# A recurrence layer: exp arguments by clipping one difference, the first norm on ScalarE, the sums of past and present on GpSimd

**Trace summary.** How to read it: one execution, slowest core, us unless ns; L and a number is a source line. 1 busy time by engine, 2 the same in 40 slices (tenths; PEclk the granted TensorE clock), 3 DMA queues, 4 the chain that set the end, 5 groups by cost and what they waited for, 6 DMA issues and landing times. The chain is left out here.

```text
span 953.1 us, 17855 instructions
## 1 busy us (share of the span) xinstructions
PE 747.2 (78%) x5888; PEld 532.6 (56%) x5888; DVE 732.6 (77%) x1973; ACT 479.1 (50%) x923; POOL 410.9 (43%) x431
## 2 busy tenths in 40 slices
PE   3487888998837578887577778776589999999993
PEld 1265666666626467776244445454456666666662
DVE  4575888777736988878689999999757887778872
ACT  4243655554533244442244333554477767776771
POOL 7442656554643622322323234332354555455452
PEclk8798999999967799988788877988789999999997
DMA  5414333221040000000000000000000000000003
GB/s 143 91 37 79 69 71 70 57 55 32 6 126 1 0 1 1 0 0 1 1 1 0 0 0 0 0 0 1 0 1 1 1 1 1 0 0 0 1 1 88
DMA packets 31635, 22.41 MB, mean 24 GB/s; under 512 B 6302, under 2 KB 30540, under 8 KB 31564
## 3 DMA queue, kind: packets, MB, share of 16 engines
q1 hardware_dynamic: 31564, 21.50, 10.5%
HBM read 6.41 MB, written 2.10 MB: 9 GB/s over the span
## 5 line engine op out<-in xcount | busy, mean ns | idle before, releaser
L1286 POOL TENSOR_TENSOR re_weighed_low<-re_weighed,re_weighed_high 128x512 fp32r<-128x512 f32 x64 | 86.0, 1343 | 110.5 <-ACT re_weighed_high L1346 108.8
L583 DVE TENSOR_REDUCE at_neg_max<-bank 128x4 f32<-128x512 f32 x128 | 86.1, 686 | 54.4 <-PE bank L454 53.4
L268 POOL TENSOR_SCALAR_AFFINE_SELECT at_probs<-at_probs 128x512 f32<-128x512 f32 x128 | 81.0, 635 | 102.9 <-ACT at_probs L363 101.8
L1479 DVE TENSOR_TENSOR re_weighed<-re_hidden,bank 128x512 f32<-128x512 f32 x120 | 81.5, 684 | 56.6 <-ACT re_hidden L1334 43.6
L363 ACT ACTIVATE at_probs<-bank 128x512 f32<-128x512 f32 x128 | 75.8, 596 | 91.8 <-PE bank L480 91.6
L1334 ACT ACTIVATE re_hidden<-bank,b 128x512 f32<-128x512 f32 x128 | 87.5, 684 | 31.8 <-PE bank L861 30.4
L1346 ACT ACTIVATE re_weighed_high<-re_weighed 128x512 fp32r<-128x512 f32 x120 | 75.4, 628 | 30.2 <-DVE re_weighed L1479 29.3
L1417 PE MATMUL bank<-re_weighed_high,re_high_w 128*128 128x512 f32 x128 | 72.9, 569 | 2.9 <-DVE re_weighed_low L1286 2.4
L859 PE MATMUL bank<-rer_x_high,high_w 128*128 128x512 f32 x128 | 55.1, 430 | 7.9 <-PEq L1716 7.9
L449 PE MATMUL bank<-at_mask,ident_bf 128*128 128x512 bf16 x128 | 51.3, 401 | 12.2 <-DVE at_neg_max L583 8.3
L480 PE MATMUL bank<-at_q_rows,at_k_rows 128*128 128x128 bf16 x512 | 49.7, 222 | 6.5 <-DMA at_q_rows<-at_max_partsT 5.6
(11 more groups left out here) (315 smaller groups left out, 2096.7 us busy)
## 6 DMA issues: line engine op xcount, KB each, us to landing
at_q_rows<-at_q SPq DMA_DIRECT2D x48, 128.0 KB
at_k_rows<-at_k SPq DMA_DIRECT2D x48, 128.0 KB
out<-x_tokens SPq DMA_DIRECT2D x1, 2048.0 KB, 8.7
w<-in_L_ffn_eW SPq DMA_DIRECT2D x2, 960.0 KB
at_q_rows<-at_max_partsT SPq DMA_DIRECT2D x48, 8.0 KB, 2.3
x_tokens<-in_L_attn_x SPq DMA_DIRECT2D x1, 256.0 KB, 2.8
gate<-in_L_ffn_experts_gate SPq DMA_DIRECT2D x1, 256.0 KB, 9.2
up<-in_L_ffn_experts_up SPq DMA_DIRECT2D x1, 256.0 KB, 10.1
```

The source lines that it names most:

```text
L268: pool.affine_select(out=slot, in_=slot, compare_op=ALU.is_ge, fill=0.0, base=0, pattern=[[0, GROUP], [1, P]], channel_multiplier=-1)\
L583: dve.tensor_reduce(neg_max[:, t, g * GROUP:(g + 1) * GROUP], score_bank[u % 2][:, :].rearrange("p (j k) -> p j k", k=P), AX.X, ALU.max, n ...
L1286: engine.tensor_tensor(weighed_low[:, s, :], source[:, i % HIDDEN, :], weighed_high[:, s, :].bitcast(FP32), ALU.subtract).then_inc(done, 1)
L1479: dve.tensor_tensor(weighed[:, i % HIDDEN, :], hidden[:, i % HIDDEN, :], coef_bank[(p + i) % 2][:, :], ALU.mult).then_inc(weighed_done, 1)
```

**Timings so far.**

- time, median of 3 runs: 956.75 us (955.86 to 959.07)
- the profiled execution's own time: 954.96 us
- its span, first to last instruction: 953.1 us
- mean granted TensorE clock: 0.901
- busy: TensorE, VectorE, ScalarE, GpSimd: 747.2, 732.6, 479.1, 410.9 us
- the recurrence layer in the span: about 455 to 690 us

**Computes.**

```python
w = -jnp.exp(w)
def step(carry, kv_t):
    aa, bb, pp = carry
    kt, vt = kv_t
    ww = u + kt
    p = jnp.maximum(pp, ww)
    e1 = jnp.exp(pp - p)
    e2 = jnp.exp(ww - p)
    y = (e1 * aa + e2 * vt) / (e1 * bb + e2)
    ww2 = pp + w
    p2 = jnp.maximum(ww2, kt)
    e1b = jnp.exp(ww2 - p2)
    e2b = jnp.exp(kt - p2)
    return ((e1b * aa + e2b * vt, e1b * bb + e2b, p2), y)
...
rwkv = sr * wkv(time_decay, time_first, k, v)
x = x + jnp.einsum('btd,cd->btc', rwkv, Wo)
# then a norm, a feed-forward block with a squared ReLU and a sigmoid gate, and a second residual
```

**Patch.**

- The four arguments of the exponentials of a sequence were made from a maximum of their own (`now_max`) and both ends of the `top` scan. Now one difference diff = k - top is taken, and each argument is diff plus a vector over the channels, clipped at 0 from below or from above: ScalarE's `exp` takes the ones clipped from below with scale -1. Two of the clips stand before the mix of the feed-forward block on VectorE, two behind it; two of the exponentials move into the middle of ScalarE's squares.
- The first norm is applied by ScalarE (`NormOnAct`, which was there already: x * rstd + shift, with one tiny operation more on VectorE and one on GpSimd) and no longer by VectorE; in a round it stands between the application of the output norm and the move of the transposed tokens `xn2T`.
- The sums of past and present (`sum_1`, `sum_v`) are done by GpSimd, right behind the products that they follow.
- The hardware loops of the recurrence layer are written out on all four engines.
- A few semaphores are merged, in the attention layer too (left out below).

```diff
@@ -1010,6 +1007,7 @@
                         if not last and i == 3:
                             r.exponents(act, b + 1)
                         if last and i == 2:
+                            next_front.apply_x(act, 0)
                             next_front.scale_xs(act, 0, first=True)
                         if last and i == 3:
                             act.wait_ge(next_front.weights_loaded, next_front.weights_count)
@@ -1149,7 +1147,6 @@
                         if last and i == 0:
                             next_front.second_variance(dve, 0)
                         if last and i == 1:
-                            next_front.apply_x(dve, 0)
                             next_front.take_moments(dve, 1)
                         if next_last and i == 4:
                             next_front.take_moments(dve, 0)
@@ -1562,13 +1559,13 @@
 
         self.bank, self.x, self.ident, self.minus_half, self.w = bank, x, ident, minus_half, w
         self.weights_loaded, self.weights_count = weights_loaded, weights_count
-        self.norm = Norm(sb, sem, "norm", minus_half, x_loaded)
+        self.xs_done = sem("xs_done")
+        self.norm = NormOnAct(sb, sem, "norm", minus_half, x_loaded, self.xs_done)
         self.xs = sb("xs", [P, SEQS * TILES, C])
         self.var_2 = sb("var_2", [P, TILES])
         self.rstd_2 = sb("rstd_2", [P, TILES])
         self.xhat = sb("xhat", [P, TILES, C])
         self.xnT = sb("xnT", [C, 1 + TOK])
-        self.xs_done = sem("xs_done")
         self.var_2_done = sem("var_2_done")
         self.rstd_2_done = sem("rstd_2_done")
         self.xhat_done = sem("xhat_done")
@@ -1584,15 +1581,15 @@
 
     def second_variance(self, dve, b):
         var_2, rstd, done = self.var_2, self.norm.rstd, self.var_2_done
-        dve.wait_ge(self.norm.rstd_done, b + 1)
+        dve.wait_ge(self.norm.rstd_done, 2 * b + 1)
         dve.tensor_tensor(var_2[:, :], rstd[:, :], rstd[:, :], ALU.mult).then_inc(done, 1)
         dve.wait_ge(done, 3 * b + 1)
         dve.tensor_tensor(var_2[:, :], var_2[:, :], self.norm.moments[:, :, 1], ALU.mult).then_inc(done, 1)
         dve.wait_ge(done, 3 * b + 2)
         dve.tensor_scalar(var_2[:, :], var_2[:, :], EPS, None, ALU.add).then_inc(done, 1)
 
-    def apply_x(self, dve, b):
-        self.norm.apply(dve, b, self.tile(self.xs, b), self.tile(self.x, b), self.xs_done)
+    def apply_x(self, act, b):
+        self.norm.apply(act, b, self.tile(self.xs, b), self.tile(self.x, b))
 
 
     def second_power(self, pool, b, first=False):
...
@@ -1722,9 +1721,15 @@
                     pool.wait_ge(scans, 3 * b + 1)
                     pool.tensor_tensor(past_1[:, :], exps[:, 2, :], denom[:, 0:TOK], ALU.mult)\
                         .then_inc(past_done, 1)
+                    pool.wait_ge(exps_done, 4 * b + 4)
+                    pool.wait_ge(past_done, 2 * b + 1)
+                    pool.tensor_tensor(sum_1[:, :], past_1[:, :], exps[:, 3, :], ALU.add).then_inc(sums_done, 1)
                     pool.wait_ge(scans, 3 * b + 3)
                     pool.tensor_tensor(past_v[:, :], exps[:, 2, :], numer[:, 0:TOK], ALU.mult)\
                         .then_inc(past_done, 1)
+                    pool.wait_ge(now_v_done, b + 1)
+                    pool.wait_ge(past_done, 2 * b + 2)
+                    pool.tensor_tensor(sum_v[:, :], past_v[:, :], now_v[:, :], ALU.add).then_inc(sums_done, 1)
 
                 def add(b):
                     pool.wait_ge(yn_done, 4 * b + 4)
@@ -1750,7 +1755,7 @@
                 past(0)
                 norm_x.take_power(pool, 2)
                 body(0, start=True)
-                with pool.Fori(1, SEQS - 3) as b:
+                for b in range(1, SEQS - 3):
                     body(b)
                 body(SEQS - 3, after=2)
                 body(SEQS - 2, after=1)
@@ -1766,8 +1771,9 @@
                     act.activation(tanh_r[:, :], r_bank[:, :], ACT.Tanh, scale=0.5).then_inc(tanh_done, 1)
 
                 def exponent(b, n):
-                    act.wait_ge(args_done, 5 * b + 2 + n)
-                    act.activation(exps[:, n, :], args[:, n, :], ACT.Exp).then_inc(exps_done, 1)
+                    act.wait_ge(args_done, 4 * b + n + 1)
+                    act.activation(exps[:, n, :], args[:, n, :], ACT.Exp, scale=(-1.0, 1.0)[n % 2])\
+                       .then_inc(exps_done, 1)
 
                 def move_x2T(b):
                     act.wait_ge(x2T_moved, b + 1)
@@ -1776,6 +1782,8 @@
 
                 def squares(b, after):
                     for f in range(FCH):
+                        if after >= 1 and f in (1, 2):
+                            exponent(b + 1, f + 1)
                         n = b * FCH + f
                         act.wait_ge(f_done, n + 1)
                         act.activation(relu[:, f, :], f_bank[f % 2][:, :], ACT.Relu).then_inc(relu_done, 1)
@@ -1796,14 +1804,14 @@
                 def body(b, start=False, second=False, after=2):
                     if not start:
                         apply_3(b - 1, second)
-                    if after >= 1:
-                        exponent(b + 1, 0)
-                    else:
+                    if after >= 2:
+                        first.apply_x(act, b + 2)
+                    if after == 0:
                         r.normalize(act, 0, first=True)
                     move_x2T(b)
                     if after >= 1:
-                        for n in range(1, 4):
-                            exponent(b + 1, n)
+                        exponent(b + 1, 0)
+                        exponent(b + 1, 1)
                     else:
                         r.move_xT(act, 0, 0)
                     gate_g(b)
@@ -1815,6 +1823,7 @@
 
                 act.wait_ge(weights_loaded, weights_count)
                 act.activation(exp_decay[:, :], w["decay"][:, :], ACT.Exp).then_inc(decay_done, 1)
+                first.apply_x(act, 1)
                 first.scale_xs(act, 1)
                 gate_r(0)
                 for n in range(4):
@@ -1823,7 +1832,7 @@
                 gate_r(1)
                 body(0, start=True)
                 body(1, second=True)
-                with act.Fori(2, SEQS - 2) as b:
+                for b in range(2, SEQS - 2):
                     body(b)
                 body(SEQS - 2, after=1)
                 body(SEQS - 1, after=0)
@@ -1909,11 +1918,11 @@
                 project_k(0)
                 project_vr(0)
                 first.move_x(pe, 1)
-                pe.wait_ge(args_done, 5)
+                pe.wait_ge(diff_done, 1)
                 project_k(1)
                 project_x1(0)
                 project_vr(1)
-                with pe.Fori(0, SEQS - 2) as b:
+                for b in range(0, SEQS - 2):
                     body(b)
                 body(SEQS - 2, after=1)
                 body(SEQS - 1, after=0)
@@ -1921,27 +1930,21 @@
 
             @block.vector
             def _(dve):
-                def first_args(b):
-                    k, u = k_bank, w["first"][:, :]
+                def scan_top(b):
                     dve.wait_ge(kvr_done, 3 * b + 1)
-                    dve.tensor_tensor_scan(top[:, 1:1 + TOK], decay[:, :].to_broadcast([C, TOK]), k[:, :],
+                    dve.tensor_tensor_scan(top[:, 1:1 + TOK], decay[:, :].to_broadcast([C, TOK]), k_bank[:, :],
                                            START, ALU.add, ALU.max).then_inc(top_done, 1)
+
+                def subtract_top(b):
                     dve.wait_ge(top_done, b + 1)
-                    dve.scalar_tensor_tensor(out=now_max[:, :], in0=k[:, :], scalar=u, in1=top[:, 0:TOK],
-                                             op0=ALU.add, op1=ALU.max).then_inc(args_done, 1)
-                    dve.scalar_tensor_tensor(out=args[:, 0, :], in0=top[:, 0:TOK], scalar=decay[:, :],
-                                             in1=top[:, 1:1 + TOK], op0=ALU.add, op1=ALU.subtract)\
+                    dve.tensor_tensor(diff[:, :], k_bank[:, :], top[:, 0:TOK], ALU.subtract).then_inc(diff_done, 1)
+
+                def clip(b, n):
+
+                    dve.wait_ge(diff_done, b + 1)
+                    shift = (exp_decay[:, :], w["first"][:, :])[n // 2]
+                    dve.tensor_scalar(args[:, n, :], diff[:, :], shift, 0.0, ALU.add, (ALU.max, ALU.min)[n % 2])\
                        .then_inc(args_done, 1)
-
-                def last_args(b):
-                    k, u = k_bank, w["first"][:, :]
-                    dve.tensor_tensor(args[:, 1, :], k[:, :], top[:, 1:1 + TOK], ALU.subtract)\
-                       .then_inc(args_done, 1)
-                    dve.wait_ge(args_done, 5 * b + 1)
-                    dve.tensor_tensor(args[:, 2, :], top[:, 0:TOK], now_max[:, :], ALU.subtract)\
-                       .then_inc(args_done, 1)
-                    dve.scalar_tensor_tensor(out=args[:, 3, :], in0=k[:, :], scalar=u, in1=now_max[:, :],
-                                             op0=ALU.add, op1=ALU.subtract).then_inc(args_done, 1)
 
```

(66 more changed lines are left out.)

**Predicted.** The prediction took VectorE to bound the recurrence layer, at 23.5 us a round with a wait at the mix instead of 27.00. Savings of 20 and 2 us less about 1 gave 956.75 - 21 = about 936 us, range 924 to 947.

**Effect.** The kernel now needs 1.6% less time.

The changed kernel takes 942.98 us (median of 4 runs, 937.26 to 944.39) beside 956.31 us for the kernel before (4 runs, 953.82 to 959.07): 13.3 us less by the medians, and a ratio, from the timed runs, of 0.9838 with a 95% interval of 0.9813 to 0.9863 (the two medians alone give 0.986). The profiled execution took 943.07 us, with a span of 941.1 us and a granted clock of 0.908.

The account below looks back on a forecast made before the run.

Parts of the forecast that it names:

- The pace: In the recurrence layer VectorE bounds a round; what leaves it counts until another chain takes over; alone about 21 us.
- The terms of what it removed: VectorE, per round: norm 3.37 us, sums about 0.69 each, loops about 0.4, argument exchange 0.2 to 1.5; in all 5.5 to 6.
- The loops: Loop overhead of the recurrence layer on VectorE: about 0.4 us a round removed, as an estimate.
- The norm's price: Applying the first norm on VectorE costs 3.37 us a round beside GpSimd's multiplying, 1.11 with GpSimd quiet.
- The clips: VectorE's five argument operations become one difference and four clips, 0.35 to 0.69 us each; saves 0.2 to 1.5 us a round.
- The step that failed: ScalarE's gate and two norms stand ahead of the `xn2T` move, so VectorE waits one to three microseconds at the mix.
- The sum: 23.5 us a round: six rounds save 20 us, the seventh 2, about 1 lost in the layer before; 956.75 - 21.
- The wait that the prediction named: VectorE waits one to three microseconds at the mix, for the move on ScalarE that follows the gate product.
- The rival: ScalarE's longer queue delays move, exponentials and sums in turn: a round 28 us, the kernel 963 us; chance of slower 0.04.

**Why the prediction was right in direction, and 7 us too low.**

**The main cause.** The kernel became 13.3 us faster because the application of the first norm, 3.4 us a round, left VectorE, the engine that sets the pace of the recurrence layer. With only this, the written-out loops and the merged semaphores the kernel took 941.84 us, as much as with the whole change (942.98); with the norm alone put back on VectorE the changed kernel took 954.07. In order, from the kernel before: the loops written out bring 957.1 to 953.7, the norm on ScalarE 953.7 to 941.8, the sums on GpSimd 941.8 to 936.1, and the clipped arguments with their exponentials, as scheduled, take it back to 943.0. The last two steps compare kernels that were timed beside different runs of the kernel before, but the traces say the same: the seven rounds of the layer took 185.8 us before and, in this order, 182.9, 172.8, 165.4 and 173.1.

**The pace.** The prediction said that VectorE bounds the layer and that what leaves it counts until another chain takes over. That held. In a middle round VectorE was busy 26.1 of 27.0 us before. It is busy 21.1 to 21.3 us now, where the prediction said about 21. (The terms of what it removed add up to 5.4 to 6.7 us a round; it wrote 5.5 to 6.) The loops, put at 0.4 us, were worth 0.7 in the middle looped rounds.

**The norm's price.** The prediction priced it at 3.37 us because GpSimd multiplies beside it, not at the 1.11 us that the same four instructions took ahead of the first round. Put back into the changed kernel they took 3.49 us, and the kernel 954.07 us. The prediction called GpSimd quiet at that 1.11, which is not quite so: a small operation of 4 columns ran beside it. But the other norm of the round, of the same shape, took 1.11 us with GpSimd idle (from 595.34 to 601.76), and in the middle round GpSimd was at work on 512 columns until 608.12, nearly to the norm's end at 608.46:

```profile
460.68 1.05 POOL L1603 TENSOR_TENSOR rf_rstd<-rf_var,minus_half 128x4 f32<-128x4 f32 x1 [1.39 <-DVE rf_var L1592]
596.77 1.11 DVE L63 TENSOR_SCALAR rk_xhat<-rk_x,rk_norm_moments,rk_norm_rstd 128x128 f32<-128x128 f32 x4
606.86 1.26 POOL L1732 TENSOR_TENSOR x_tokens<-x_tokens,rk_yn 128x512 f32 x1
```

The Trainium skill, "SBUF — State Buffer", section "SBUF: two separate sides", has a VectorE instruction in a two-port mode and a GpSimd instruction lock each other out of a shared pair of ports; 1.11 against 3.37 and 3.49 us agrees with it.

**The clips.** The prediction left a clip between 0.35 and 0.69 us. It takes 0.48 us, two back to back 0.88, where a subtraction of the same size takes 0.69. With the exponentials early, a round of the kernel with clips has 1.0 us less VectorE work than one without, inside the predicted 0.2 to 1.5. The Trainium skill, "VectorE: DVE Perf Modes", section "The perf-mode tier table", lists `tensor_scalar` on fp32 in SBUF at twice the rate of `tensor_tensor`; the clip, a `tensor_scalar`, is the shorter of the two here, as that has it, though at 512 columns by a third and not by half.

**The step that failed.** The prediction let VectorE wait one to three microseconds at the mix, because the gate, the output norm and the first norm stand in ScalarE's queue ahead of the move of `xn2T`. In the changed kernel the mix hardly waits: 0.9 us over seven rounds. VectorE waits instead 2.3 to 3.3 us in each round at the product of the fourth exponential with v, 18.4 us in all. The change puts the third and fourth exponential between ScalarE's squares, behind its gate; the prediction's sum has no term for that, and only its rival speaks of late exponentials. ScalarE, meanwhile, stood idle 2.7 us ahead of the gate, where the two could not pass. With those two exponentials moved ahead of the gate, and nothing else changed, the kernel took 931.01 us, 12 us less, 9.0 of them in the seven rounds. With the old arguments and all four exponentials early it took 936.12.

**The sum.** Predicted were 23.5 us a round, 20 us over six rounds, 2 in the seventh, and 1 lost in the layer before: 21 us. The first six rounds went from 161.3 to 148.3 us, 24.7 each: 13 us, not 20. The seventh gained nothing (24.5 to 24.7 us), since it has the same wait (2.7 us) and one more for GpSimd's sum (0.7). From the last gate of the expert layer on ScalarE to the first round, 44.8 us became 42.5, 2.3 shorter rather than 1 longer: ScalarE had waited 1.28 us there for VectorE to apply the norm, and had room for it. The rest of the span, which the change hardly touches, differs by about 3 us to the other side between the two profiled executions; the timed runs of the changed kernel alone lie up to 7 us apart.

**The wait that the prediction named** is there, one behind the other. With the exponentials early, VectorE waits 1.55 us at the mix for `xn2T`, with a middle round of 23.8 us, close to the 23.5 that the prediction gave for the change as it stood. That its time of 936 us is only 7 us off is therefore in part luck: a wait of about the predicted size stood at another place, for another reason.

**The rival** (a longer ScalarE queue delays the move, the exponentials and the sums, makes the round 28 us and the kernel 963) did not come true as a whole. Its late exponentials did: they cost 7 to 12 us by the medians, 7.7 to 9.0 in the seven rounds, which the norm and the sums more than pay for.

**What stays open.** With the norm back on VectorE, the wait for the fourth exponential was shorter in the first and the seventh round, where TensorE was granted its full clock (1.00, where the changed kernel had 0.79). Whether moving the norm brought that about is not shown.

**What to carry to other kernels.**

When work leaves the engine that sets the pace, walk its queue again and ask at each instruction whether its input is now the late one: here VectorE lost 4.8 us of work a round, and 2.3 to 3.3 us came back as one new wait, for an exponential whose input had been ready for 5 us. Put such small producers where their engine waits anyway; an instruction behind a wait in an in-order queue is as late as that wait, however free the engine looks. And measure the parts of a combined change by undoing one at a time: the whole here equalled its largest part, because a second part's gain and a third part's loss cancelled. Compare the part of the trace that the change touches beside the whole time: of the 12 us that the early exponentials brought by the medians, 9 lay in the layer itself.

**What the runs showed of the hardware that was not expected.**

Written-out loops alone gave 3.4 us (957.1 to 953.7): a middle looped round cost VectorE 0.7 us more than the same round written out, 0.37 of it at the jump back. Also, a VectorE sum of two tensors grew beside GpSimd, as if it waited inside its own duration: the sum of past and present took 0.69 us in a middle round of the kernel before, where GpSimd had nothing under way when it began, and 1.77 us (549.39 to 551.16) in the kernel with only the norm and the loops changed, where GpSimd's residual sum ran from 549.33 to 550.61:

```profile
549.39 1.77 DVE L1961 TENSOR_TENSOR rk_sum<-rk_past,rk_exps 128x512 f32<-128x512 f32 x1
549.33 1.28 POOL L1730 TENSOR_TENSOR x_tokens<-x_tokens,rk_yn 128x512 f32<-128x512 f32 x1
```

And one instruction group of TensorE, the gate product of 16 matmuls, took 3.63 us in a round of the changed kernel, at a granted clock of 0.54 after two idle times of 2.06 and 1.27 us, and 2.05 us at 1.00 in the first round of the kernel with the norm back on VectorE, after a single idle time of 0.87 us.
